# A transformer layer on eight cores: the feed-forward in pairs of tiles, seven half-depth products for eight

## Chip, cores and metric

The kernel runs on the eight cores of one Trainium2 chip. Each core computes one batch item, 2048 rows of 2048 features, and they exchange nothing. The metric is the time of one execution on the slowest core, in microseconds, as the median of several runs.

## What is computed

```python
x = x + layernorm(attn(layernorm(x), W_q, W_kv, W_o))    # 16 heads of 128
x = x + layernorm(ffn(layernorm(x), W, b, lora_A, lora_B, gate_w, gate_b))

# attn: q, kv = x W_q', x W_kv'; FFT over each head's 128 features, each spectrum
# scaled to length 1, kv summed over the rows so far, product, inverse FFT, times W_o'
# ffn, for each row of the normed x (D = O = 2048, E = 8 experts, R = 16, top 2):
base = x @ W.T + b
logits = x @ gate_w.T + gate_b
gates = softmax(top2(logits))
out = base + sum(gates[e] * (x @ lora_A[e].T) @ lora_B[e].T for e in top2)
```

## The kernel before

The program writes one stream of instructions for each engine by hand (`Lane`); what one lane needs of another it waits for by semaphore, and each lane works strictly in the order in which the Python calls stand. The order of those calls is thus the schedule. `dve` is VectorE, `act` ScalarE, `pe` TensorE, `sp` the queue of SyncE from which most transfers start, `pool` GpSimd's.

The rows are cut into 16 tiles of 128. The first half of the time is the attention's projections and spectra, and stays as it is. Then comes a loop over the 16 tiles: `out_mm` multiplies by `W_o` (64 matmuls of 512 columns, sum over 16 chunks), `attn_norm` norms the result and adds x, and `next_norm` writes the normed rows of the tile as bf16 to `XN` (L700). `transpose_xn` has SP transpose `XN` by DMA into `VH` (L711), where chunk c of tile t lies at column c * 2048 + t * 128: all 16 tiles stay in SBUF. The next tile's L700 waits until that transpose has landed. In the same loop the pool queue loads the 16 chunks of the feed-forward's weight; chunks 14 and 15 come last, once tile 15 has begun.

The feed-forward takes one tile after the other. For each, `ffn_mm` (L835) multiplies 16 chunks into each of four PSUM banks of 512 columns, `lora_mm` (L842) adds one matmul for the experts, and `ffn_half` (L846) adds the bias on VectorE for two banks at a time and takes the statistics (L857). `lora_head` (L781) is sixteen narrow matmuls of 136 columns into bank 6, for gates and the experts' first factor, and then seven small steps on VectorE with one on ScalarE between, of which the last (L808) frees bank 6. `lora_turn` (L816) turns their result over by TensorE in bank 7 and copies it out by ScalarE. `ffn_norm` (L859) ends the tile: the rest of the statistics, two small steps on ScalarE (`rstd`), the shift of the rows that were kept in `x1s` (L867), and the sum into `Y` (L870), which SP stores. Banks 0 to 5 serve as three pairs in turn. `last_tile_end` (L874) does the last tile in quarters.

## Time and profile before

| | us |
|---|---|
| median of three runs | 1015.45 |
| lowest and highest | 1014.9, 1016.09 |
| span of the profiled execution, slowest core | 1012.8 |
| spans of its eight cores | 1003.6 to 1012.8 |
| first matmul of the feed-forward, profiled core | 745.5 |
| period of a feed-forward tile | 15.67 |
| TensorE on the chain of work that ended last | 90% of the span |

The span runs from the first to the last instruction of the slowest core, in one profiled execution. The time of a run is a little longer than the span. PE is TensorE, PEld its loads of weights (the operand that stays), DVE VectorE, ACT ScalarE, SP SyncE. A busy share is an average over stages; what a stage is bound by shows in its own window.

### The profile page before, as it was taken

The numbers are of one execution on the slowest core, as the hardware profiler recorded it, in microseconds if no ns is written. First come the engines' busy times: TensorE is split into PE (matmuls) and PEld (weight loads), VectorE is DVE, ScalarE is ACT, GpSimd is POOL, SyncE is SP. The second block draws the span as 40 slices with busy tenths as digits, with TensorE's granted clock in tenths as the row PEclk, the third lists the DMA queues.
The fourth block names the chain that finished last, engine by engine and source line by source line (L and its number), as shares of the span: only waits on it lengthen the run. The fifth ranks groups of instructions, "written<-read, shape, count | busy, mean of one in ns | idle before, by whom it ended". The sixth has DMA issues, their size and how long they took to land.

```text
span 1012.8 us, 14429 instructions; the slowest of 8 cores (1003.6 to 1012.8 us)
## 1 busy us (share of the span) xinstructions
PE 990.4 (98%) x5272; PEld 478.8 (47%) x5272; DVE 590.6 (58%) x850; ACT 340.2 (34%) x569; POOL 59.3 (6%) x114
## 2 busy tenths in 40 slices
PE   7989999999999999999999999999989999999996
PEld 6444444444444444444444444444435444444442
DVE  2134765445554456555467687676665656557565
ACT  4245766766667755656330000000000000000001
POOL 7000000000000000000001000000000000000000
PEclk9999999999999999999999999999989999999999
DMA  9996455664555322220085999998994233132222
GB/s 128 163 168 109 79 97 97 107 109 85 91 110 105 65 41 42 42 39 4 14 307 108 125 167 181 181 130 148 171 211 112 94 116 122 66 125 94 94 104 84
DMA packets 66822, 112.26 MB, mean 111 GB/s; under 512 B 37312, under 2 KB 45504, under 8 KB 64192
## 3 DMA queue, kind: packets, MB, share of 16 engines
q0 software_dynamic: 15840, 51.42, 33.8%
q1 hardware_dynamic: 50912, 59.91, 20.6%
q8 instruction: 43, 0.70, 0.3%
q14 instruction: 27, 0.22, 0.1%
HBM read 120.79 MB, written 33.55 MB: 152 GB/s over the span
## 4 chain that ended last, share of the span: by engine, by line
PE 90%; DMA 6%; DVE 1%; issue 1%; POOL 1%; DVEq 1%; ACT 0%; ACTq 0%; POOLq 0%; SPq 0%
PE PS L364 43%; PE PS L835 22%; PE PS L650 16%; PE PS L298 3%; DMA XT<-xt 2%; DMA XT<-wt 2%; PE PS L787 1%; DMA VH<-WK 1%; PE PS L403 1%; PE PS L842 1%; PE PS L322 1%; DMA x1s<-WK 1%; DVEq L81 0%; POOL WK L98 0%; DVE WK L684 0%
## 5 line engine op out<-in xcount | busy, mean ns | idle before, releaser
L364 PE MATMUL PS<-XT,WK 128*128 128x512 bf16 x2048 | 481.6, 379 | 2.4 <-DMA XT<-xt 2.4
L364 PEld LDWEIGHTS PS<-XT,WK 128*128 128x128 bf16 x2048 | 195.9, 98 | 220.3 <-issue 5.2
L650 PE MATMUL PS<-XT,VH 128*128 128x512 bf16 x1024 | 221.3, 379 | 0.0
L835 PE MATMUL PS<-WK,VH 128*128 128x512 bf16 x896 | 206.6, 382 | 0.0
L650 PEld LDWEIGHTS PS<-XT,VH 128*128 128x128 bf16 x1024 | 100.2, 98 | 120.8
L835 PEld LDWEIGHTS PS<-WK,VH 128*128 128x128 bf16 x896 | 87.1, 99 | 102.0 <-issue 3.6
L396 DVE TENSOR_TENSOR WK<-WK 128x1024 bf16<-128x1024 bf16 x60 | 41.5, 692 | 152.5 <-ACT WK L388 152.5
L662 ACT ACTIVATE SM<-SM 128x1 f32<-128x1 f32 x48 | 14.1, 295 | 260.8 <-DVE SM L698 109.8
L280 ACT ACTIVATE WK<-PS 128x512 bf16<-128x512 f32 x116 | 68.0, 591 | 58.5 <-PE PS L298 57.1
L388 ACT ACTIVATE WK<-PS 128x1024 bf16<-128x1024 f32 x60 | 61.4, 1024 | 35.2 <-PE PS L364 31.6
L851 DVE TENSOR_TENSOR XT<-PS,XT 128x1024 f32<-128x1024 f32 x31 | 38.0, 1224 | 51.7 <-PE PS L818 47.6
L412 ACT ACTIVATE WK<-PS 128x512 f32<-128x512 f32 x64 | 38.2, 598 | 77.1 <-PE PS L403 76.0
L259 ACT ACTIVATE WK<-WK 128x2048 bf16<-128x2048 bf16 x32 | 60.9, 1903 | 9.7 <-DMA WK<-wkv 8.2
L429 DVE TENSOR_TENSOR_SCAN WK<-WK,SM 128x2048 bf16<-128x2048 bf16 x14 | 61.9, 4425 | 1.2
L298 PEld LDWEIGHTS PS<-PHIT,WK 128*128 128x128 bf16 x512 | 38.0, 99 | 30.2 <-issue 5.0
L672 DVE BATCH_NORM_STATS2 SM<-PS 128x6 f32<-128x512 f32 x64 | 40.7, 686 | 18.8 <-PE PS L650 18.8
L298 PE MATMUL PS<-PHIT,WK 128*128 128x128 bf16 x512 | 47.4, 221 | 3.9 <-DVE WK L263 3.5
L422 DVE TENSOR_TENSOR WK<-WK 128x1024 bf16<-128x1024 bf16 x60 | 41.1, 686 | 13.8 <-ACT WK L415 13.8
L280 ACT ACTIVATE VH<-PS 128x512 bf16<-128x512 f32 x64 | 37.8, 591 | 33.2 <-PE PS L322 32.3
L261 DVE TENSOR_SCALAR SM<-SM 128x1 f32<-128x1 f32 x32 | 4.9, 154 | 71.8 <-ACT WK L259 71.1
L415 ACT ACTIVATE WK<-WK 128x512 bf16<-128x512 f32 x64 | 40.4, 631 | 8.6
L800 ACT ACTIVATE SM<-SM 128x8 f32<-128x8 f32 x16 | 4.8, 301 | 114.1 <-DVE SM L798 114.1
(79 smaller groups left out, 668.9 us busy)
## 6 DMA issues: line engine op xcount, KB each, us to landing
out<-XT SPq DMA_DIRECT2D x15, 1024.0 KB, 4.7
WK<-wkv POOLq DMA_DIRECT2D x16, 512.0 KB, 6.0
WK<-wq POOLq DMA_DIRECT2D x16, 512.0 KB, 6.5
WK<-wot POOLq DMA_DIRECT2D x16, 512.0 KB, 7.9
wos<-VH SPq DMA_DIRECT2D x32, 256.0 KB, 8.6
XT<-wos SPq DMA_DIRECT2D x4, 2048.0 KB, 9.0
WK<-x POOLq DMA_DIRECT2D x16, 512.0 KB, 7.6
x1s<-WK SPq DMA_DIRECT2D x16, 512.0 KB, 8.4
```

The costliest lines, as they stand in the source:

```text
L259: t_sum = act.mark(lambda e: e.activation(RAW[i], RAW[i], AF.Identity, accum_out=SUM[k]))
L280: tok = act.mark(lambda e: e.activation(dst, src, AF.Identity))
L298: return e.matmul(bank(b, k * 128, (k + 1) * 128), RAW[i][:, c * 128:(c + 1) * 128], PHIT[:, :], start=True, stop=True)
L364: return e.matmul(bank(bk + r), WF[s % 3][:, c * 256 + r * 128:c * 256 + (r + 1) * 128], XT[:, b * 8192 + c * 512:b * 8192 + (c + 1) * 512 ...
L388: evac_tok[i] = act.mark(lambda e: e.activation(dst, src, AF.Identity))
L396: dve.do(lambda e: e.tensor_mul(sq.rearrange("p (r t) -> p r t", r=2), src, src))
L415: inv_tok[i] = act.mark(lambda e: e.activation(INV[i % 2], LNT[i % 2], AF.Exp, scale=-0.5))
L422: inv_free[i % 2] = dve.mark(lambda e: e.tensor_mul(t, t, inv))
L429: tok = dve.mark(lambda e: e.tensor_tensor_scan(KC[:, r * 2048:(r + 1) * 2048], spec(2 * p)[:, r * 2048:(r + 1) * 2048], zb, 0.0, ALU.add, ...
L650: return e.matmul(bank(bk), VH[:, c * 2048 + t * 128:c * 2048 + (t + 1) * 128], XT[:, nn * 8192 + c * 512:nn * 8192 + (c + 1) * 512], star ...
L672: dve.do(lambda e, nn=nn: e.bn_stats(ST[:, 6 * nn:6 * nn + 6], bank(ybank(t, nn))))
L835: pe.do(lambda e, c=c: e.matmul(bank(bk), VH[:, c * 2048 + t * 128:c * 2048 + (t + 1) * 128], wchunk(c, nn * 512, (nn + 1) * 512), start=( ...
```

## The change

Two tiles of rows, X1 and X2, are split in depth (chunks 0 to 7 and 8 to 15), and 1024 columns of the weight are split in two parts of 512, in depth likewise. The four blocks of the result then come from seven products of half depth (8 matmuls each) in place of eight. Tiles 0 and 1 are computed as before, tiles 2 to 15 in seven pairs, each pair in two halves n of 1024 columns.

- `weight_sum`: five sums or differences of weight blocks for each n, once, on VectorE: ten calls of three instructions. They lie in `XT`, where `W_o` was, or in place.
- `row_sum`: five sums or differences of row blocks for each pair, on VectorE.
- For each (pair, n): `stage_a` products 5 and 2, a negated copy by ScalarE; `seed` writes their combination into a third bank on VectorE; `stage_b` adds product 3 and product 4 onto the banks of 5 and 2, and VectorE moves both out with the bias; `stage_c` adds product 1 onto the seeded bank, which ScalarE copies to a fourth; `stage_d` adds products 7 and 6 onto these two, and VectorE adds the blocks of `stage_b` and takes the statistics. The experts' matmul goes along with products 3, 4, 7, 6; for 7 and 6 with the difference of both tiles' turned factors (`pair_turns`).
- Only four tiles' transposed rows are resident. `next_norm` of tiles 4 to 15 has SP store the rows to DRAM (`xn`); `refill` transposes them from there, two tiles per pair.
- The shift of the kept rows goes to ScalarE (`shift_of`). `Y` has four buffers, in `VH`.
- The first two tiles' order is new: for tile 0 the chunks 0 to 13 of all four banks come before chunks 14 and 15. The last two tiles end together.

The diff, cut; blank lines left out. `take_pair` hands out the bank pairs 0-1, 2-3, 4-5 in turn; `plain_mm`, `plain_lora`, `plain_half` are `ffn_mm`, `lora_mm`, `ffn_half` for tiles 0 and 1; `mean_of` is the first part of `ffn_norm`, up to the scalars. After the loop the last pair runs in the same order without `lora_head`.

```diff
+    X1R = [WK[:, 32896 + i * 2048:32896 + (i + 1) * 2048] for i in range(3)]
+    Y = [VHF[:, 4 * k:4 * k + 4, 256:768] for k in range(4)]
...
-        dve.wait(t_rs3, xnt_ready.get(t - 1))
+        dve.wait(t_rs3, xn_free.get(t - 1))
...
+    def send_xn(t):
         sp.wait(xn_tok[t])
-        dst = VH.rearrange("p (c n) -> p c n", c=16)[:, :, t * 128:(t + 1) * 128]
-        l_xnt.count += 16
-        sp.do(lambda e: e.dma_start_transpose(dst, XN).then_inc(l_xnt.sem, 16))
-        xnt_ready[t] = (l_xnt.name, l_xnt.sem, l_xnt.count)
+        if t < RESIDENT:
+            transpose_into(t, XN)
+            xn_free[t] = xnt_ready[t]
+        else:
+            xn_stored[t] = xn_free[t] = l_xns.start(sp, xn_d.ap()[t * 128:(t + 1) * 128, :], XN)
...
     def lora_turn(t):
+        src = PSB[:, 7 * 1024 + (t % 2) * 128:7 * 1024 + (t % 2 + 1) * 128]
+        dst = TURN[(t // 2) % 2][t % 2]
         pe.wait(xas_tok[t], bank_free[7], t_ident)
-        xat_mm[t] = pe.mark(lambda e: e.transpose(PSB[:, 7 * 1024:7 * 1024 + 128], XAS[t % 2], IDENT[:, :]))
-        act.wait(xat_mm[t], lora_done.get(t - 2))
-        xat_ready[t] = bank_free[7] = act.mark(
-            lambda e: e.activation(XAST[t % 2], PSB[:, 7 * 1024:7 * 1024 + 128], AF.Identity))
+        xat_mm[t] = pe.mark(lambda e: e.transpose(src, XAS[t % 2], IDENT[:, :]))
+        act.wait(xat_mm[t], turn_free.get(t // 2 - 2))
+        turned[t] = bank_free[7] = act.mark(lambda e: e.activation(dst, src, AF.Identity))
...
+    def weight_sum(kind, n):
+        for a, b in SPANS:
+            if kind == 6:
+                args = (s_rows(6, a, b, n), w_rows(a, b, n, 0), w_rows(a, b, n, 1))
+                op = ALU.add
+            elif kind == 7:
+                args = (s_rows(7, a, b, n), w_rows(8 + a, 8 + b, n, 0), w_rows(8 + a, 8 + b, n, 1))
+                op = ALU.add
+            elif kind == 1:
+                args = (s_rows(1, a, b, n), w_rows(a, b, n, 0), w_rows(8 + a, 8 + b, n, 1))
+                op = ALU.add
+            elif kind == 3:
+                args = (w_rows(a, b, n, 1), w_rows(a, b, n, 1), w_rows(8 + a, 8 + b, n, 1))
+                op = ALU.subtract
+            else:
+                args = (w_rows(8 + a, 8 + b, n, 0), w_rows(8 + a, 8 + b, n, 0), w_rows(a, b, n, 0))
+                op = ALU.subtract
+            for c in range(a, b):
+                dve.wait(w_landed[c], w_landed[8 + c])
+            if kind in (3, 4):
+                dve.wait(f_tok[(1, 2 * n)], f_tok[(1, 2 * n + 1)])
+            wsum_tok[(kind, n)] = dve.mark(
+                lambda e, args=args, op=op: e.tensor_tensor(args[0], args[1], args[2], op))
...
+    def row_sum(p, kind):
+        t1, t2 = 2 * p, 2 * p + 1
+        a, b, op = {1: (xn_half(t1, 0), xn_half(t2, 1), ALU.add),
+                    2: (xn_half(t2, 0), xn_half(t2, 1), ALU.add),
+                    5: (xn_half(t1, 0), xn_half(t1, 1), ALU.add),
+                    6: (xn_half(t2, 0), xn_half(t1, 0), ALU.subtract),
+                    7: (xn_half(t1, 1), xn_half(t2, 1), ALU.subtract)}[kind]
+        dve.wait(xnt_ready[t1], xnt_ready[t2], asum_read.get(kind))
+        asum_tok[(p, kind)] = dve.mark(lambda e: e.tensor_tensor(ASUM[kind], a, b, op))
...
+    def product_of(p, n, kind, b, first, more=()):
+        if (p, kind) in asum_tok:
+            pe.wait(asum_tok[(p, kind)])
+        else:
+            pe.wait(xnt_ready[2 * p], xnt_ready[2 * p + 1])
+        if kind in (2, 5):
+            pe.wait(*[w_landed[c] for c in range(16)])
+        else:
+            pe.wait(wsum_tok[(kind, n)])
+        steps = [(left(p, kind, c), right(kind, n, c)) for c in range(8)] + list(more)
+        tok = None
+        for k, (l, r) in enumerate(steps):
+            def mm(e, k=k, l=l, r=r):
+                return e.matmul(bank(b), l, r, start=(first and k == 0), stop=(k == len(steps) - 1),
+                                skip_group_check=True)
+            tok = pe.mark(mm) if k == len(steps) - 1 else pe.do(mm)
+        asum_read[kind] = tok
+        return tok
...
+    def pair_turns(p):
+        x1, x2, d, nd = TURN[p % 2]
+        dve.wait(turned[2 * p], turned[2 * p + 1], turn_free.get(p - 2))
+        dve.do(lambda e: e.tensor_tensor(d, x1, x2, ALU.subtract))
+        turn_diff[p] = dve.mark(lambda e: e.tensor_tensor(nd, x2, x1, ALU.subtract))
+    def stage_a(p, n):
+        b = take_pair()
+        u = unit[(p, n)] = dict(s=b, r=b + 1)
+        pe.wait(bank_free[u["r"]])
+        m5 = product_of(p, n, 5, u["r"], True)
+        act.wait(m5, rc_read[0])
+        u["rc"] = act.mark(lambda e: e.activation(
+            RC, bank(u["r"]).rearrange("p (c n) -> p c n", c=8), AF.Identity, scale=-1.0))
+        pe.wait(bank_free[u["s"]])
+        u["m2"] = product_of(p, n, 2, u["s"], True)
...
+    def seed(p, n):
+        u = unit[(p, n)]
+        b = take_pair()
+        u["v"], u["v2"] = b, b + 1
+        dve.wait(u["rc"], u["m2"], bank_free[u["v"]])
+        u["seed"] = rc_read[0] = dve.mark(lambda e: e.tensor_tensor(
+            bank(u["v"]).rearrange("p (c n) -> p c n", c=8), RC,
+            bank(u["s"]).rearrange("p (c n) -> p c n", c=8), ALU.subtract))
+    def stage_b(p, n):
+        u = unit[(p, n)]
+        x1, x2, _, _ = TURN[p % 2]
+        pe.wait(u["rc"], turned[2 * p], turned[2 * p + 1], t_bbt)
+        u["c12"] = product_of(p, n, 3, u["r"], False, [(x1, b_part(n, 1))])
+        pe.wait(u["seed"])
+        u["c21"] = product_of(p, n, 4, u["s"], False, [(x2, b_part(n, 0))])
+        for key, t, k, b in (("c12", 2 * p, 1, "r"), ("c21", 2 * p + 1, 0, "s")):
+            dve.wait(u[key], t_bias, out_stored[t % 4])
+            bank_free[u[b]] = dve.mark(lambda e, t=t, k=k, b=u[b]: e.tensor_tensor(
+                y_part(t, n, k), bank(b), bias_part(n, k), ALU.add))
+    def stage_c(p, n):
+        u = unit[(p, n)]
+        pe.wait(u["seed"])
+        m1 = product_of(p, n, 1, u["v"], False)
+        act.wait(m1, bank_free[u["v2"]])
+        u["v2copy"] = act.mark(lambda e: e.activation(bank(u["v2"]), bank(u["v"]), AF.Identity))
+    y_done = {}
+    def stage_d(p, n, which=(7, 6)):
+        u = unit[(p, n)]
+        _, _, d, nd = TURN[p % 2]
+        for kind in which:
+            t, k, b, lo, c = ((2 * p, 0, u["v"], d, 2 * p + 1) if kind == 7 else
+                              (2 * p + 1, 1, u["v2"], nd, 2 * p))
+            pe.wait(u["v2copy"], turn_diff[p])
+            tok = product_of(p, n, kind, b, False, [(lo, b_part(n, k))])
+            if n == 1:
+                turn_free[p] = tok
+            dve.wait(tok)
+            other = y_part(c, n, k)
+            bank_free[b] = y_done[t] = dve.mark(lambda e, t=t, k=k, b=b, other=other: e.tensor_tensor(
+                y_part(t, n, k), bank(b), other, ALU.add))
+            stats(t, n)
...
+    def stats(t, n):
+        dve.drain()
+        for j in (2 * n, 2 * n + 1):
+            dve.do(lambda e, j=j: e.bn_stats(stat[t % 2][:, 6 * j:6 * j + 6], Y[t % 4][:, j, :]))
...
+    def finish(t):
+        y, x1 = Y[t % 4], X1R[t % 3].rearrange("p (j n) -> p j n", j=4)
+        dve.wait(x1_shifted[t])
+        x1r_free[t % 3] = tok = dve.mark(
+            lambda e: e.scalar_tensor_tensor(y, y, scal[t % 2][2], x1, ALU.mult, ALU.add))
+        sp.wait(tok)
+        out_stored[t % 4] = l_out[t % 4].start(
+            sp, out_d.ap()[t * 128:(t + 1) * 128, :].rearrange("p (j n) -> p j n", j=4), y)
+        if t + 3 < NT:
+            x1r_load(t + 3)
+    def refill(p):
+        for t in (2 * p + 4, 2 * p + 5):
+            if t >= NT:
+                continue
+            sp.wait(xn_stored[t], rows_read[p])
+            for kind in (1, 2, 5, 6, 7):
+                sp.wait(asum_tok.get((p, kind)))
+            transpose_into(t, xn_d.ap()[t * 128:(t + 1) * 128, :])
...
+    for nn in range(4):
+        plain_mm(0, nn, early)
+        if nn == 1:
+            lora_head(0)
+    lora_turn(0)
+    plain_mm(0, 0, late)
+    plain_mm(0, 1, late)
+    plain_lora(0, 0)
+    plain_lora(0, 1)
+    lora_head(1)
+    weight_sum(6, 0)
+    plain_half(0, 0)
+    plain_mm(0, 2, late)
+    plain_mm(0, 3, late)
+    plain_lora(0, 2)
+    plain_lora(0, 3)
+    lora_turn(1)
+    plain_half(0, 1)
+    mean_of(0)
+    weight_sum(7, 0)
+    plain_mm(1, 0, every)
+    plain_lora(1, 0)
+    plain_mm(1, 1, every)
+    plain_lora(1, 1)
+    shift_of(0)
+    weight_sum(1, 0)
+    row_sum(1, 2)
+    row_sum(1, 5)
+    plain_half(1, 0)
+    weight_sum(6, 1)
+    lora_head(2)
+    plain_mm(1, 2, every)
+    plain_lora(1, 2)
+    finish(0)
+    weight_sum(4, 0)
+    weight_sum(3, 0)
+    lora_head(3)
+    plain_mm(1, 3, every)
+    plain_lora(1, 3)
+    lora_turn(2)
+    lora_turn(3)
+    row_sum(1, 1)
+    LAST = NT // 2 - 1
+    for p in range(1, LAST):
+        q = p - 1
+        first = p == 1
+        stage_a(p, 0)
+        refill(q)
+        if first:
+            plain_half(1, 1)
+        pair_turns(p)
+        if not first:
+            row_sum(p, 1)
+        seed(p, 0)
+        if not first:
+            stage_d(q, 1)
+        row_sum(p, 7)
+        row_sum(p, 6)
+        if first:
+            mean_of(1)
+        else:
+            mean_of(2 * q)
+            mean_of(2 * q + 1)
+        stage_b(p, 0)
+        stage_c(p, 0)
+        if first:
+            weight_sum(1, 1)
+            weight_sum(7, 1)
+            weight_sum(4, 1)
+            weight_sum(3, 1)
+        lora_head(2 * p + 2)
+        stage_a(p, 1)
+        seed(p, 1)
+        if p + 1 <= LAST:
+            row_sum(p + 1, 2)
+            row_sum(p + 1, 5)
+        if not first:
+            shift_of(2 * q)
+        shift_of(2 * q + 1)
+        stage_d(p, 0)
+        if not first:
+            finish(2 * q)
+        lora_head(2 * p + 3)
+        finish(2 * q + 1)
+        stage_b(p, 1)
+        rows_read[p] = unit[(p, 1)]["c21"]
+        stage_c(p, 1)
+        lora_turn(2 * p + 2)
+        lora_turn(2 * p + 3)
...
+    s0 = last_finish(2 * p)
+    stage_d(p, 1, (6,))
+    s1 = last_finish(2 * p + 1)
+    last_store(2 * p, s0)
+    last_store(2 * p + 1, s1)
...
```

## Rows read from the trace of the kernel before

**Rows 1.** Spans and granted clocks: core, first to last instruction, mean clock.

```profile
core 3: 1012.8 us, clock 0.993
core 4: 1003.6 us, clock 0.998
```

**Rows 2.** The page's engines: busy us, share of the span, instructions.

```profile
PE 990.4 (98%) x5272; PEld 478.8 (47%) x5272; DVE 590.6 (58%) x850; ACT 340.2 (34%) x569; POOL 59.3 (6%) x114
```

**Rows 3.** Groups: names, shapes, count | busy us, mean ns | idle before.

```profile
L857 DVE BATCH_NORM_STATS2 SM<-XT 128x6 f32<-128x512 f32 x62 | 39.9, 685 | 2.8
...
L870 DVE SCALAR_TENSOR_TENSOR XT<-XT,SM 128x2048 f32<-128x2048 f32 x15 | 35.3, 2351 | 1.4
...
L882 DVE TENSOR_TENSOR XT<-PS,XT 128x512 f32<-128x512 f32 x2 | 1.4, 692 | 3.2 <-PE PS L842 3.2
...
L396 DVE TENSOR_TENSOR WK<-WK 128x1024 bf16<-128x1024 bf16 x60 | 41.5, 692 | 152.5 <-ACT WK L388 152.5
```

**Rows 4.** Order of time, one tile: start us, us, engine, line, what [idle before].

```profile
902.60 1.11 PE L787 MATMUL PS<-WK,VH 128*128 128x136 bf16 x16
...
902.93 1.23 DVE L851 TENSOR_TENSOR XT<-PS,XT 128x1024 f32<-128x1024 f32 x1 [0.26 <-PE PS L842]
...
904.25 1.28 DVE L857 BATCH_NORM_STATS2 SM<-XT 128x6 f32<-128x512 f32 x2
905.45 0.15 DVE L794 TENSOR_TENSOR SM<-PS,SM 128x8 f32<-128x8 f32 x1
...
907.12 0.35 DVE L808 SCALAR_TENSOR_TENSOR WK<-PS,SM 128x128 bf16<-128x128 f32 x1
...
910.88 0.22 PE L818 MATMUL PS<-IDENT,WK 128*128 128x128 bf16 x1
...
911.20 0.28 ACT L821 ACTIVATE WK<-PS 128x128 bf16<-128x128 bf16 x1 [4.72 <-PE PS L818]
...
913.83 0.27 DVE L862 BATCH_NORM_AGGREGATE SM<-SM 128x2 f32<-128x24 f32 x1
...
914.86 0.16 DVE L864 SCALAR_TENSOR_TENSOR SM<-SM 128x1 f32<-128x1 f32 x1 [0.77 <-ACT SM L664]
...
918.27 1.11 PE L787 MATMUL PS<-WK,VH 128*128 128x136 bf16 x16
```

**Rows 5.** Order of time on VectorE, in the attention part.

```profile
484.85 1.22 DVE L451 TENSOR_TENSOR VH<-WK 128x2048 bf16<-128x2048 bf16 x1
485.99 1.22 DVE L452 TENSOR_TENSOR VH<-WK 128x2048 bf16<-128x2048 bf16 x1
```

**Rows 6.** Order of time on TensorE where the feed-forward begins.

```profile
745.47 3.19 PE L835 MATMUL PS<-WK,VH 128*128 128x512 bf16 x14
...
750.61 0.38 PE L835 MATMUL PS<-XT,VH 128*128 128x512 bf16 x1 [1.96 <-DMA XT<-wt]
...
753.36 0.59 PE L835 MATMUL PS<-XT,VH 128*128 128x512 bf16 x1 [2.37 <-DMA XT<-wt]
...
753.74 5.77 PE L835 MATMUL PS<-WK,VH 128*128 128x512 bf16 x14
```

**Rows 7.** Windows: us, busy by engine; then TensorE clock, DMA share, GB/s.

```profile
757.00:759.00 2.00, 2.00 (x6) 0.74 (x5) 0.00 (x0) 0.00 (x0) 0.00 (x0) 0.51 1.01 389
885.00:917.00 32.00, 32.00 (x175) 15.62 (x174) 20.02 (x35) 2.16 (x8) 0.00 (x0) 1.00 0.29 99
```

**Rows 8.** Order of time on TensorE of core 4, the same place.

```profile
750.60 1.11 PE L787 MATMUL PS<-WK,VH 128*128 128x136 bf16 x16
```

**Rows 9.** Order of time on VectorE: the last of the attention part.

```profile
755.09 0.81 DVE L700 TENSOR_SCALAR WK<-WK,SM 128x2048 bf16<-128x2048 bf16 x1 [1.02 <-DMA VH<-WK]
```

**Rows 10.** Transposes of the normed rows (L711), from issue to landing.

```profile
DMA to landing us min/median/max: 4.3/7.3/16.2
```

**Rows 11.** Order of time: TensorE's last matmul, VectorE's last four operations.

```profile
1003.79 0.38 PE L842 MATMUL PS<-WK 128*128 128x512 bf16 x1
...
1007.61 2.74 DVE L898 SCALAR_TENSOR_TENSOR XT<-XT,SM 128x512 f32<-128x512 f32 x4
```

More of the change, by code:

```diff
@@ L191, in build_nc @@
     GR = SM[:, 114:115]
+    FNMR = [SM[:, 116 + i:117 + i] for i in range(2)]
     PS = nc.alloc_psum_tensor("PS", [128, 4096], F32)
@@ L770, in build_nc @@
             t_bias = l_bias.start(sp, BIAS, bias_d.ap())
-            sp.wait(y_tok[(15, 1)])
-            for k in range(3):
-                x1r_load(k)
         attn_norm(t)
@@ L777, in build_nc, with xn, xn_half @@
             x_load(t + 1)
-    xat_ready = {}
-    xat_mm = {}
+    for k in range(3):
+        x1r_load(k)
+    def xn(t, c):
+        return VH[:, c * 2048 + (t % RESIDENT) * 128:c * 2048 + (t % RESIDENT + 1) * 128]
+    def xn_half(t, hi):
+        return VHC[:, 8 * hi:8 * hi + 8, (t % RESIDENT) * 128:(t % RESIDENT + 1) * 128]
+    xas_tok = {}
+    turned = {}
+    turn_free = {}
     def lora_head(t):
@@ L786, in mm @@
             def mm(e, c=c):
[L787 removed]
+                return e.matmul(bank(6, 0, 136), xn(t, c),
                                 AGW[:, c * 136:(c + 1) * 136], start=(c == 0), stop=(c == NCH - 1))
@@ new lines, in build_nc @@
+    p, q = LAST, LAST - 1
+    stage_a(p, 0)
+    pair_turns(p)
+    row_sum(p, 1)
+    seed(p, 0)
+    stage_d(q, 1)
+    row_sum(p, 7)
+    row_sum(p, 6)
+    mean_of(2 * q)
+    mean_of(2 * q + 1)
+    stage_b(p, 0)
+    stage_c(p, 0)
+    stage_a(p, 1)
+    seed(p, 1)
+    shift_of(2 * q)
+    shift_of(2 * q + 1)
+    stage_d(p, 0, (7,))
+    finish(2 * q)
+    finish(2 * q + 1)
+    stage_b(p, 1)
+    stage_c(p, 1)
+    stage_d(p, 0, (6,))
+    stage_d(p, 1, (7,))
+    l_fin = [[Landing(nc, "fin%d%d" % (i, j)) for j in range(4)] for i in range(2)]
@@ new lines, in last_store @@
+    def last_store(t, shifted):
+        i = t % 2
+        rs = (RS, RS3)[i]
+        y, x1 = Y[t % 4], X1R[t % 3]
+        for j in range(4):
+            dve.wait(shifted[j])
+            tok = dve.mark(lambda e, j=j: e.scalar_tensor_tensor(
+                y[:, j, :], y[:, j, :], rs, x1[:, j * 512:(j + 1) * 512], ALU.mult, ALU.add))
+            sp.wait(tok)
+            final.append(l_fin[i][j].start(
+                sp, out_d.ap()[t * 128:(t + 1) * 128, j * 512:(j + 1) * 512], y[:, j, :]))
```

231 lines of the change are left out of this document (119 added, 112 removed).

## The prediction

> **What bounds the kernel now.** I read the spans of the cores first, then the shares of the engines, then the groups and the order of time of the feed-forward (from 745 us on). The profiled core is the slowest, 1012.8 us; core 4 needs 1003.6 [rows 1]. TensorE is busy 98% of the span and VectorE 58% [rows 2], so TensorE bounds. The reader should see the period of a tile there: the narrow matmuls of `lora_head` start at 902.60 and at 918.27, 15.67 us apart [rows 4]. That is 68 matmuls of 512 columns at 0.216 (14 take 3.19 us, the last one 0.38, so 2.81/13 [rows 6]) = 14.69, sixteen of 136 columns at 0.059 (0.89/15) = 0.95 [rows 4], and a turn. Nothing waits. VectorE's work for the tile is some 11.7 us: a half 2.52 (902.93 to 905.45), twice; `lora_head` 2.02 (905.45 to 907.47); the norm 1.19 to the shift's scalar (913.83 to 915.02) and about 3.3 behind it [rows 3, 4].
>
> One more place matters. On core 3 the first tile's matmuls wait 1.96 and 2.37 us for weight rows 14 and 15, and then 14 matmuls take 5.77 us instead of 3.19, at a granted clock of 0.51, which is the 1.2 GHz level [rows 6, 7]. On core 4 `lora_head(0)` starts at 750.60, with no gap ahead of it [rows 8]. That is most of the 9 us between the cores.
>
> The sum below is made against the profiled execution: its span is 1012.8, the median of three runs 1015.45, 2.65 more. I add the change of the span to the median.
>
> **Unit costs on VectorE**, start to start. Operations with no drain between them overlap by some 0.08 us: two bn_stats of 0.685 [rows 3] take 1.20 (904.25 to 905.45 [rows 4]); two bf16 additions of 2048 start 1.14 apart though each lasts 1.22 [rows 5]. So a bf16 addition of 1024 (0.692 [rows 3]), which is one `row_sum`, costs 0.61, and one `weight_sum` of 2048 + 1024 + 1024 costs 2.36. One step of `stage_d` is an f32 addition of 512 (0.69 [rows 3]), a drain 0.08 and two bn_stats 1.20: 1.97. The two additions of `stage_b` are 1.3, a `seed` 0.7, `mean_of` 1.19 and a drain, 1.25, `finish` 2.3 (2.351 [rows 3]), `lora_head` 2.0, the two turn differences 0.4 (between the 0.15 of 8 elements and the 0.35 of L808 [rows 4]). No row has a `seed`, which reads and writes PSUM, nor a sum over runs of 128; I take the rows of equal size. ScalarE gets two negated copies, two bank copies and two shifts per pair; it is busy for 2.16 of 32 us now [rows 7], so they lie beside the rest.
>
> **Part 1, seven products for eight.** A pair takes 2 x 7 x 8 + 8 = 120 wide matmuls instead of 136: 25.92 us. Two `lora_head` add 1.9. Beside that stands a new wait: the two `lora_turn` of a pair now follow each other, and the second needs bank 7, which ScalarE frees by its copy. Turn at 910.88, copy from 911.20 for 0.28 [rows 4], and some 0.1 back to TensorE: 0.7 us in which TensorE has nothing else queued. TensorE's period is 28.55 against 31.35, a gain of 2.8 for each of the pairs 2 to 6.
>
> VectorE in the same period: four steps of `stage_d` 7.9, `stage_b` twice 2.6, five row sums 3.05, differences 0.4, seeds 1.4, means 2.5, two `lora_head` 4.0, two `finish` 4.6 = 26.5 us. Its forced idle is about 1.5: for products 7 and 2, and at the first `lora_head`. It comes to about 28, within half a microsecond of TensorE. I take 28.55.
>
> **Part 2, the start.** TensorE begins at 745.47 [rows 6], VectorE is still in the norm of tile 15 until 755.9 [rows 9]. Now 56 early matmuls and one `lora_head` come first, to 758.5. The weights are there by 753.4 [rows 6], so the gap and its slow clock go, some 7 us on this core. Then VectorE sets the time. `lora_head(0)` is done at 757.9, and VectorE idles until `lora_head(1)` reaches it at 761.15 (turn and its copy 0.7, six matmuls 1.3 of which four lie beside the copy, 0.95, and 0.2 of hand-over behind the 0.2 that the last matmul takes). From there without a gap: `lora_head` 2.0, weight sum 2.4, two halves 5.0, mean 1.25, two weight sums 4.7, two row sums 1.2, half 2.5, weight sum 2.4, to 782.6; `lora_head(2)` to 784.6; `finish(0)`, two weight sums and `lora_head(3)` 9.05, to 793.65. TensorE is ready for `lora_head(3)` at 775.3, but bank 6 is freed only by `lora_head(2)` on VectorE, behind all that: 9.4 us of stall. After 17 more matmuls (789.3) the last turn waits for 793.65: 4.4 more. Pair 1 starts at 793.9.
>
> In pair 1 VectorE has four more weight sums ahead of `lora_head(4)`: row sum, half and differences to 797.2, seed at 797.7, two row sums and the mean to 800.9, `stage_b` to 802.8, weight sums to 812.2, `lora_head(4)` to 814.2. TensorE wants `lora_head(5)` at 811.3 and waits 3.1 us. VectorE then has a seed, two row sums, two `stage_d` steps and `lora_head(5)`: 822.1. Pair 2 could start at 822.3. But after waits of 4.3 us in all the trace shows 14 matmuls at 0.40 each [rows 6], so the 3.1 us stall can cost TensorE 0 to 2.8 more, of which 0.7 is hidden. I take 1.4: 823.7. Five periods bring pair 7 to 966.5.
>
> **Part 3, the end.** In the last pair VectorE gets its first `stage_d` step at 18.6 (85 matmuls, 18.4, and a hand-over), and then has four such steps 7.9, two `finish` 4.6, `stage_b` 1.3, two means 2.5, 0.3 behind ScalarE's shifts, and the sums for eight stores at 0.68 (four take 2.74 now [rows 11]), 5.45: 40.6. The last landing takes 2.4, as now (1007.61 + 2.74 to 1012.8 [rows 1, 11]). That is 43.0: 966.5 + 43.0 = 1009.5. From TensorE's last matmul to the end it is 13 us, against 8.8 now (1003.79 + 0.2 to 1012.8 [rows 1, 11]): 4 us given back.
>
> **Part 4, the normed rows.** Twelve transposes leave the stage before; stores of the same rows take their place on SP's queue. TensorE waits for neither there, so I cost that at nothing; its cover is TensorE's own work, and it would cost only if a store landed later than the transpose did. They return as two transposes per pair in `refill`, queued on SP ahead of the pair's stores and row loads. Transposes landed 4.3, 7.3, 16.2 us after issue (least, median, most) [rows 10]. They can start some 2.5 us before the next pair's first matmul. The first tile is wanted 13 us into that pair by `lora_head`, the second at 18.5 by a row sum: two medians in a row land at 12. Hidden.
>
> The change of the span is 1009.5 - 1012.8 = -3.3, so 1012.2 us.
>
> **Against a rule.** The rows show overlap: 1.20 us for two operations of 0.685 [rows 3, 4]. The Trainium skill's page "VectorE: DVE Perf Modes", section "The DRAIN you can't avoid", says that the next operation does not start until the pipe is empty, and that chaining without semaphores saves nothing. By that rule the sum would be that of rival A. The trace disagrees for this kernel's undrained operations; the new ones mostly carry waits, which no row here isolates.
>
> **The rivals.**
> - A, VectorE's operations do not overlap where each has a wait of its own. A weight sum then costs 2.85, and each other one 0.16 more (its overlap, and the 0.08 that stands behind a drain), of which a pair has about seven: 5 us over ten weight sums, 2 us on the other work of the start, 1 us in the tail. VectorE's period becomes 29.1 instead of 28.55, 2.8 over five pairs. End +11: 1023. It decides as soon as VectorE's work in a pair passes 28.5 us. Against it the overlap above; for it that the margin is 0.5 us.
> - B, transposes out of DRAM come late. For it: 16.2 us was seen. Against it: this stage's transfers fill 0.29 of the DMA engines [rows 7]. It decides when two in a row need over 23 us (18.5 + 2.5 and VectorE's 2 us of idle). At 13 us each it costs 3 us in each of six pairs: 1030.
> - C, sums over runs of 128 elements at one element per cycle: 0.53 more for each of 35 row sums. VectorE's period is 30.7: about 1025.
> - D, no low clock after the stalls (-1.4) and turns without a wait (-0.6 per pair, -3): 1007.8. It needs VectorE at under 28 us.
>
> **How the numbers follow.** Forecast 0.55 (1008 to 1017), A 0.17, B 0.10, C 0.06, D 0.12. Within 0.2%, about what a measurement can tell from no change, is 1013.4 to 1017.5. Faster: D and two thirds of the forecast, 0.49. Same: the rest of it and an edge of A, 0.22. Slower 0.29. The forecast's own range is 1008 to 1017; that for 8 in 10 reaches down to D and up to A: 1007 to 1024.
>
> **What would show it.** Right: the slowest core no longer waits for weight rows; TensorE waits 9 us at `lora_head(3)`, 4 at the turn behind it, 3 at `lora_head(5)`; pairs 2 to 6 take 28.5 us with 0.7 at the second turn; the last matmul lies 13 us ahead of the end. Wrong: pairs of 29 us or more ended by VectorE (A, C) or by a transpose (B), a start stage whose stalls sum to under 12 us, or matmuls that are not spaced 0.216.

## The result, and the profile after

The changed kernel takes 1017.99 us, median of 13 runs, against 1015.45: a ratio of 1.0034 [1.0022, 1.0047]. It is slower by 0.34%, some 3.4 us. In some runs one half of the chip is slower, whatever the kernel (three of these 13, four of 13 of the kernel before); such runs are in the medians, here and below, but not in the ratios, so where the two disagree the ratio counts. The forecast was 1012.2, 3.3 us faster. The profiled execution took 1016.39 us; its slowest core, core 3, spans 1014.8 us where the kernel before spans 1012.8 [rows 1], and the fastest now needs 6 us more than then.

The lines on the cores, from the view of the cores, and the line of the engines' shares, from the page:

```profile
core 3: 1014.8 us, clock 0.984
core 4: 1010.3 us, clock 0.990
core 7: 1009.7 us, clock 0.989
...
PE 969.7 (96%) x5160; PEld 468.7 (46%) x5160; DVE 634.5 (63%) x957; ACT 385.7 (38%) x616; POOL 59.6 (6%) x114
```

TensorE has lost two points of its share and VectorE gained five [rows 2]. Fewer matmuls, but also idle time where there was none. The view of TensorE's waits names it (microseconds in total, times, longest; only the lines of the feed-forward):

```profile
PE PS L819 <- DVE WK L840: 12.0, 2, 9.8
PE PS L852 <- ACT WK L854: 5.7, 6, 1.0
...
PE PS L852 <- DVE WK L840: 2.6, 2, 1.6
...
PE PS L819 <- DMA VH<-xn: 0.2, 1, 0.2
```

L819 is `lora_head`'s narrow matmuls and L852 the turn; L840 is the last VectorE step of `lora_head`, which frees bank 6, and L854 ScalarE's copy, which frees bank 7. No wait for weight rows is left [rows 6 had 1.96 and 2.37 us]. A wait is counted from the end of the matmul before it; since matmuls start 0.216 us apart but the last one lasts 0.38, each wait costs 0.16 more than it shows. In order of time on TensorE (start, duration, and the idle time ahead with what ended it):

```profile
747.13 6.21 PE L1105 MATMUL PS<-WK,VH 128*128 128x512 bf16 x28
...
786.89 1.97 PE L819 MATMUL PS<-WK,VH 128*128 128x136 bf16 x16 [9.80 <-DVE WK L840]
788.66 4.94 PE L1105 MATMUL PS<-WK,VH 128*128 128x512 bf16 x14
...
795.88 0.22 PE L852 MATMUL PS<-IDENT,WK 128*128 128x128 bf16 x1 [1.58 <-DVE WK L840]
795.93 1.24 PE L955 MATMUL PS<-WK,VH 128*128 128x512 bf16 x5
...
815.69 1.63 PE L819 MATMUL PS<-WK,VH 128*128 128x136 bf16 x16 [2.24 <-DVE WK L840]
817.11 3.08 PE L955 MATMUL PS<-WK,VH 128*128 128x512 bf16 x8
...
825.08 0.22 PE L852 MATMUL PS<-IDENT,WK 128*128 128x128 bf16 x1 [0.95 <-ACT WK L854]
...
854.10 0.22 PE L852 MATMUL PS<-IDENT,WK 128*128 128x128 bf16 x1 [0.95 <-ACT WK L854]
...
867.49 1.11 PE L819 MATMUL PS<-WK,VH 128*128 128x136 bf16 x16 [0.22 <-DMA VH<-xn]
...
969.47 0.22 PE L852 MATMUL PS<-IDENT,WK 128*128 128x128 bf16 x1
970.64 0.22 PE L852 MATMUL PS<-IDENT,WK 128*128 128x128 bf16 x1 [0.95 <-ACT WK L854]
...
1000.26 0.38 PE L955 MATMUL PS<-WK,BONES 128*128 128x512 bf16 x1
```

The lines show three parts of the feed-forward: a start with three waits for VectorE (to 795.93; the first, 0.99 us at the turn of tile 1, is not among the lines), pair 1 with a fourth (to 825.08), then pairs of 29.1 us (from the turn at 825.08 to that at 970.64 are five: 145.56 / 5), and an end of 14.2 us behind the last matmul (1000.26 + 0.38 to 1014.8).

Two windows of the same core (busy time and count of each engine, granted clock, DMA share, GB/s) show a stretch behind the long wait and one whole pair:

```profile
786.00:789.00 3.00, 2.11 (x17) 1.95 (x18) 2.85 (x6) 0.00 (x0) 0.00 (x0) 0.50 0.02 5
854.00:883.00 29.00, 28.23 (x154) 13.61 (x154) 22.08 (x46) 7.84 (x13) 0.00 (x0) 1.00 0.58 141
```

In the pair TensorE is busy for 28.23 of 29 us, VectorE for 22.08.

### The profile page after: what moved, and what is told of

Read it like the earlier page. It is cut to its first block, busy times and chain, and to the rows that moved or that the text cites. A ratio compares the mean times of both kernels' runs of the same rounds, so it can differ in the third digit from the quotient of the medians.

```text
span 1014.8 us, 14516 instructions; the slowest of 8 cores (1009.7 to 1014.8 us)
## 1 busy us (share of the span) xinstructions
PE 969.7 (96%) x5160; PEld 468.7 (46%) x5160; DVE 634.5 (63%) x957; ACT 385.7 (38%) x616; POOL 59.6 (6%) x114
## 4 chain that ended last, share of the span: by engine, by line
PE 84%; DMA 6%; DVE 5%; issue 2%; DVEq 1%; ACT 1%; SPq 0%; ACTq 0%; POOLq 0%
PE PS L373 41%; PE PS L659 22%; PE PS L955 13%; DMA WK<-wkv 5%; PE PS L307 3%; PE PS L331 1%; PE PS L412 1%; PE PS L1105 1%; DVEq L81 1%; PE PS L819 1%; DMA VH<-xn 1%; DVE VH L1075 1%; DVE XT L905 1%; DVE WK L905 1%; DVE SM L1051 0%
## 5 line engine op out<-in xcount | busy, mean ns | idle before, releaser
L659 PE MATMUL PS<-XT,VH 128*128 128x512 bf16 x1024 | 221.3, 379 | 0.0
L659 PEld LDWEIGHTS PS<-XT,VH 128*128 128x128 bf16 x1024 | 100.2, 98 | 120.8
L955 PE MATMUL PS<-XT,VH 128*128 128x512 bf16 x392 | 95.9, 379 | 0.0
L955 PE MATMUL PS<-WK,VH 128*128 128x512 bf16 x392 | 94.8, 383 | 0.0
L397 ACT ACTIVATE WK<-PS 128x1024 bf16<-128x1024 f32 x60 | 61.4, 1024 | 35.0 <-PE PS L373 31.5
L955 PEld LDWEIGHTS PS<-XT,VH 128*128 128x128 bf16 x392 | 38.3, 98 | 46.3
L955 PEld LDWEIGHTS PS<-WK,VH 128*128 128x128 bf16 x392 | 37.9, 99 | 42.7 <-issue 1.6
L307 PEld LDWEIGHTS PS<-PHIT,WK 128*128 128x128 bf16 x512 | 38.2, 99 | 31.9 <-issue 6.9
```

Of the source, the lines that this page charges most:

```text
L307: return e.matmul(bank(b, k * 128, (k + 1) * 128), RAW[i][:, c * 128:(c + 1) * 128], PHIT[:, :], start=True, stop=True)
L397: evac_tok[i] = act.mark(lambda e: e.activation(dst, src, AF.Identity))
L659: return e.matmul(bank(bk), VH[:, c * 2048 + t * 128:c * 2048 + (t + 1) * 128], XT[:, nn * 8192 + c * 512:nn * 8192 + (c + 1) * 512], star ...
L955: return e.matmul(bank(b), l, r, start=(first and k == 0), stop=(k == len(steps) - 1), skip_group_check=True)
```

## The experiments

The theory under test is called W in the expectations: the time is lost to what VectorE must do before it can free bank 6 at the start, the sums of weights above all, and to the second turn of each pair, and what is won at the first tile comes from the new order of its matmuls alone. All ratios are to the kernel before, timed on the same chip.

**The order of the first tile alone.** The kernel before, with the early matmuls of tile 0 put first and `lora_head(1)` moved behind them; no product is saved.

```diff
-    ffn_mm(0, 0, every)
-    ffn_mm(0, 1, every)
-    lora_head(0)
-    ffn_mm(0, 2, every)
-    ffn_mm(0, 3, every)
-    lora_head(1)
+    for nn in range(4):
+        ffn_mm(0, nn, early)
+        if nn == 1:
+            lora_head(0)
     lora_turn(0)
-    ffn_mm(1, 0, every[:8])
+    for nn in range(4):
+        ffn_mm(0, nn, late)
...
     ffn_half(0, 0)
+    lora_head(1)
...
```

> The kernel before with one part of the change alone: for tile 0 the chunks 0 to 13 of all four banks come ahead of chunks 14 and 15. Everything else as before, eight products. Theory W: the wait of 4.3 us for the last weight rows and the 2.8 us at 1.2 GHz behind it go on the odd cores, the slowest core then runs as core 4 does: 1006 to 1009. Then the part of the gain that I gave to the start belongs to this reorder, not to the products, and the products alone cost 9 to 12 us. Rival S (the slowest core is slow for what happens ahead of the feed-forward): 1013 to 1015.

Measured: 1008.79 against 1015.09, ratio 0.9938 [0.9925, 0.9951]. TensorE, on core 3, its slowest:

```profile
746.85 6.21 PE L835 MATMUL PS<-WK,VH 128*128 128x512 bf16 x28
...
997.69 0.38 PE L842 MATMUL PS<-WK 128*128 128x512 bf16 x1
```

No wait stands between these two lines, and the span is 1006.9: the feed-forward takes 260.05 us, and 267.7 in the changed kernel (747.13 to 1014.8). So the reorder is worth 6.3 us by itself, and the rest of the change, whose seven products save 112 wide matmuls (24.2 us), costs some 9 us over it (9.7 by the ratios). This is also the quickest kernel of the study that computes the whole layer.

**No sums of weights.** The products read weights that were never summed; all else stays, so the output isn't the layer's.

```diff
-            wsum_tok[(kind, n)] = dve.mark(
-                lambda e, args=args, op=op: e.tensor_tensor(args[0], args[1], args[2], op))
+            wsum_tok[(kind, n)] = None
```

> The changed kernel without the thirty instructions of the ten weight sums (left out of the computation; products 1, 3, 4, 6 and 7 multiply what lies in those places). VectorE has 23.6 us less to do between 762 and 815 us. Theory W (VectorE's work sets the start, 12 us of waits at lora_head and 3 to 4 at the slow clock behind them): pair 2 begins 11 to 13 us earlier, total about 1006. Rival O (the waits come from the order of the narrow matmuls and the single bank 6, not from the amount of work): under 5 us, since lora_head(2) still stands behind both halves, the mean and the row sums.

Measured: 1002.07, ratio 0.9871 [0.9856, 0.9885], 16 us less than the changed kernel. TensorE's waits:

```profile
PE PS L852 <- ACT WK L854: 6.2, 7, 1.0
PE PS L819 <- DMA VH<-xn: 2.2, 2, 1.9
PE PS L819 <- DVE WK L840: 1.1, 1, 1.1
```

The 12.0 us at L819 have become 1.1. The waits for ScalarE stay, which is what W says of the pairs. Rival O, with under 5 us, is out. The time is also lower than W's 1006: W had pair 2 begin 11 to 13 us earlier, and it begins 16.5 earlier, 61.5 us behind the first matmul of the feed-forward (744.47 to 805.97) instead of 78.0. That is what the waits (12.0 - 1.1, and 2.6 - 1.0 at L852) and the low clock behind them (4.3 us in the changed kernel, see below) come to, 16.8.

**Row sums twice over.** Sums 6 and 7 of each pair are computed once more into spare space, 1.2 us more of VectorE per pair.

```diff
+        if kind in (6, 7):
+            spare = VHC[:, 8 * (kind - 6):8 * (kind - 6) + 8, 1920:2048]
+            dve.do(lambda e: e.tensor_tensor(spare, a, b, op))
         asum_tok[(p, kind)] = dve.mark(lambda e: e.tensor_tensor(ASUM[kind], a, b, op))
```

> The changed kernel with row sums 7 and 6 of each pair computed twice, the second copy to an unused place: 1.2 us more of VectorE's work in each pair, nothing else. Theory W (pairs bound by TensorE and the turn; VectorE idles some 3 us per pair, of which 1.35 ahead of the second seed): 0 to 1.5 us more in all, pairs stay at 29.0 to 29.2. Rival V (VectorE bounds the pairs): 1.2 us more in each of seven pairs, 7 to 8 us, about 1026.

Measured: 1020.25, ratio 1.0040 [1.0025, 1.0056], against 1.0034 for the changed kernel: 0.6 us, within both intervals. The wait for L854 is 5.7 us in six again, and the last pairs take 29.0 us (turns at 943.07 and 972.08). VectorE has slack in a pair; it doesn't set the period, and rival V is out. In pair 1, where VectorE has the sums of weights, it has none: the wait at `lora_head(5)` is 3.35 us there instead of 2.24.

**The turns apart.** The first turn of a pair moves ahead of three products (3, 4 and 1), so that ScalarE's copy of it lies beside their 26 matmuls.

```diff
         finish(2 * q + 1)
+        lora_turn(2 * p + 2)
         stage_b(p, 1)
         rows_read[p] = unit[(p, 1)]["c21"]
         stage_c(p, 1)
-        lora_turn(2 * p + 2)
         lora_turn(2 * p + 3)
```

> The changed kernel, but the first of a pair's two turns is issued ahead of stage_b of the second half instead of right ahead of the second turn; its input is ready by then. The trace of the changed kernel has 0.95 us of idle TensorE at the second turn in each pair, ended by ScalarE's copy of the first, which itself stands behind a bank copy of 0.58 us. Theory W: that idle goes, VectorE's lora_head becomes the next to be late at 0.1 to 0.3 us, pairs of 28.2, 4 to 5.5 us less in all, 1013. Rival V (VectorE bounds the pair): 0 to 2 us less.

Measured: 1012.68, ratio 0.9988 [0.9973, 1.0003], 5.3 us less than the changed kernel by the medians, 4.7 by the ratios. The wait for L854 is gone; one for a transpose has grown:

```profile
PE PS L819 <- DVE WK L840: 12.0, 2, 9.8
PE PS L852 <- DVE WK L840: 2.9, 2, 1.9
PE PS L819 <- DMA VH<-xn: 2.8, 2, 2.2
...
866.62 1.11 PE L819 MATMUL PS<-WK,VH 128*128 128x136 bf16 x16 [2.17 <-DMA VH<-xn]
```

So the turns' price is some 5.7 us, of which part is given back to a transpose that had been just in time. V, with 0 to 2 us, is out here too.

**Five of the sums on GpSimd.** The sums for the second half of the columns leave VectorE. Each sum, on either engine, now also waits for the last product with `W_o`.

```diff
+    def weight_sum(kind, n, lane=None):
+        lane = lane or dve
+        lane.wait(y_tok[(15, 3)])
...
-    weight_sum(6, 1)
+    for kind in (1, 6, 7):
+        weight_sum(kind, 1, pool)
     lora_head(2)
...
-            weight_sum(1, 1)
-            weight_sum(7, 1)
-            weight_sum(4, 1)
-            weight_sum(3, 1)
+            weight_sum(3, 1, pool)
+            weight_sum(4, 1, pool)
```

> The changed kernel with the five weight sums of the second half (n = 1) on GpSimd, which is idle in the feed-forward, instead of VectorE. VectorE has 11.8 us less to do at the start (2.4 ahead of lora_head(2), 9.4 ahead of lora_head(4)). Theory W: the wait at lora_head(3) falls from 9.8 to about 7.4, that at lora_head(5) (2.2 us, with the slow clock behind it) goes; 5 to 7 us less, about 1012. Rival G (the two engines slow each other down at SBUF, or GpSimd's sums take over 10 us each and arrive after product 3 wants them): the same time or more, 1018 to 1025, and VectorE's bf16 additions longer than 1.22 us per 2048 while GpSimd works.

Measured: 1028.2, ratio 1.0137 [1.0116, 1.0159], 10 us more than the changed kernel. Rival G has the direction, and the time lies above even its 1018 to 1025. Of its two mechanisms it is the first, the engines slowing each other: TensorE never waits for GpSimd, but for VectorE 8.1, 7.2, 4.0 and 3.3 us. In order of time, of VectorE and of GpSimd:

```profile
798.63 4.04 DVE L834 SCALAR_TENSOR_TENSOR SM<-SM 128x8 f32<-128x8 f32 x1 [0.50 <-ACT SM L832]
...
805.19 1.21 DVE L1120 TENSOR_TENSOR VH<-PS,XT 128x1024 f32<-128x1024 f32 x1
...
807.70 3.66 DVE L980 TENSOR_TENSOR PSI<-WK,PHIT 128x128 bf16<-128x128 bf16 x1
...
798.60 6.12 POOL L906 TENSOR_TENSOR WK<-WK 128x2048 bf16<-128x2048 bf16 x2 [26.85 <-PE PS L852]
804.68 2.58 POOL L906 TENSOR_TENSOR WK<-WK,XT 128x1024 bf16<-128x1024 bf16 x1
```

The step on eight elements takes 0.23 us in the changed kernel and 4.04 here, beside an addition of GpSimd that lasts 4.05. An addition with one input in PSUM (L1120) is not held up: it takes its 1.21 us beside GpSimd's sum. The work of 11.8 us (five sums at 2.36) has left VectorE, and VectorE stands still for it instead. The Trainium skill's page "SBUF — State Buffer", section "SBUF: two separate sides", says that the two share a pair of ports by an exclusive lock: a GpSimd operation, or a VectorE operation with two SBUF inputs, that starts first has the pair for its whole instruction, and the other blocks. The trace agrees, 4.04 against 0.23.

**Heads ahead of the sums.** `lora_head(2)` and `lora_head(3)` go before the sums of weights, with the same work in all.

```diff
     plain_half(0, 1)
+    lora_head(2)
     mean_of(0)
     weight_sum(7, 0)
...
     plain_lora(1, 1)
+    lora_head(3)
     shift_of(0)
...
-    lora_head(2)
...
-    lora_head(3)
...
```

> The changed kernel with the calls of lora_head(2) and lora_head(3) moved ahead, so that their steps on VectorE stand before most weight sums. The amount of work is the same, only its order changes. Rival O (the 9.8 us are a matter of order: bank 6 is freed late because lora_head(2) stands behind the sums): those 9.8 and the 1.6 at the turn go, 8 to 12 us less, 1008. Theory W (VectorE has 61 us of work between lora_head(1) and the end of lora_head(5), whatever the order, against 50 of TensorE): the wait moves to the products that need the sums, and pair 2 begins within 3 us of where it does now: 1015 to 1018.

Measured: 1016.77, ratio 1.0026 [1.0011, 1.0042], 1.1 us less (0.8 by the ratios). Rival O, with 8 to 12 us, is out. The wait has moved to the first product that reads a sum of weights (L905):

```profile
793.66 2.72 PE L955 MATMUL PS<-WK,VH 128*128 128x512 bf16 x6 [8.17 <-DVE WK L905]
```

It is the amount of VectorE's work before that product, not its order.

**Copies in place of transposes.** From here on each kernel moves the normed rows by plain copies of the same bytes to the same place, and does not turn them over, so its output isn't the layer's. The first two are the early order and the changed kernel with this edit alone (in the first, `XN` for `src`).

```diff
-        sp.do(lambda e: e.dma_start_transpose(dst, src).then_inc(land.sem, 16))
+        sp.do(lambda e: e.dma_start(dst, src.rearrange("p (c n) -> p c n", c=16)).then_inc(land.sem, 16))
```

> The kernel before with the early order of tile 0, and with plain DMA copies of the same bytes, 256 at a time, where the transposes of the normed rows were (the turning-over itself is left out of the computation). It is the baseline for the three runs beside it. TensorE and VectorE have the same instructions, so both theories expect about 1008.8 as with transposes, if the copies land within the 11 us that a tile leaves; 1000 to 1012.

Measured: 1008.19, ratio 0.9938 [0.9917, 0.9959], as with transposes.

> The changed kernel with plain copies, 256 bytes at a time, in place of every transpose of the normed rows, out of SBUF and out of DRAM (left out: the turning-over). Theory W (engines, not transfers, set the time): about 1018, and 8 to 10 us over the early order with copies, the same waits of 9.8, 1.6 and 2.2 us and six of 0.95. Rival T (part of the loss is the transposes out of DRAM): 3 us or more below 1018, with no wait for the rows.

Measured: 1017.2, ratio 1.0017 [1.0004, 1.0030]; TensorE's waits are 12.0, 5.7, 2.6 and 0.4 us, as before the edit (there 0.2 for the last). By the ratios the changed kernel is 8.0 us above the early order, with transposes it was 9.7. The 1.7 us between them are under the 3 us of rival T, and no more than the intervals leave. The copies out of DRAM are not quicker either (the twelve land after 10.6 us by the median, the transposes after 5.2), so the run shows that turning the rows over is not where the time goes; it does not take the transfers away.

**Heads first and turns apart, together** (the edits of the two runs above, on the kernel with copies).

> The changed kernel with plain copies for the transposes (left out: the turning-over), with the heads of tiles 2 and 3 first and with the two turns of a pair apart, both at once. Alone, with transposes, they gave 1.1 and 5.3 us. Theory W (two separate places): they add up, 6 to 7 us below the changed kernel with copies. Rival V (with the turn's wait gone VectorE bounds the pairs and absorbs what the start gives): 5 us below or less.

Measured: 1011.16, ratio 0.9982 [0.9970, 0.9995]. By the medians it is 6.0 us below the changed kernel with copies, by the ratios, which count here, 3.6, where the two alone gave 0.8 and 4.7. That is less than W's 6 to 7 and within rival V's 5 or less, so the time does not tell them apart. The trace speaks against V's mechanism: behind pair 1 TensorE never waits for VectorE, though three times for a copy out of DRAM (1.7 us in all). Whether the two gains add up in full is open. The wait of 8.2 us for L905 stays.

**Seven products for half of the columns.** Only the columns 0 to 1023 go through the seven products; the others keep their plain matmuls (`side_mm`), placed between. The heads of tiles 2 and 3 are first, the turns of a pair apart and `finish` earlier in it, and the last tile ends in quarters. Five sums of weights fall away, and plain work lies beside those that stay.

```diff
+            side_half(2 * q + 1)
...
-            weight_sum(1, 1)
-            weight_sum(7, 1)
-            weight_sum(4, 1)
-            weight_sum(3, 1)
...
+        side_mm(2 * p)
+        side_half(2 * p)
...
+            side_mm(2 * p + 1, (0,))
...
+            side_mm(2 * p + 1, (1,))
...
```

> A version of my own, with plain copies for the transposes as beside it (left out: the turning-over): seven products only for the first 1024 columns (n = 0) of each pair, eight for the other 1024. Five weight sums instead of ten, the heads of tiles 2 and 3 ahead of the sums, the two turns of a pair apart, the refill no longer behind a waiting store, the last tile ended in quarters as before. TensorE saves 56 matmuls, 12.1 us, of the 260.0 us of the feed-forward with the early order alone; VectorE has some 25 us of work in pairs of 29.7. Theory W (the full version loses by VectorE's work at the start, the turns and the tail): 2 to 4 us of waits in pair 1, nothing in the later pairs, 6 to 9 us below the early order with copies. Rival P (seven products lose by something in each product, such as seeded banks or matmuls slower out of summed weights): no faster than the early order with copies, and idle TensorE between the products of every pair.

Measured: 1006.65, ratio 0.9925 [0.9901, 0.9949], only 1.5 us below the early order with copies (1.3 by the ratios, which their intervals don't tell from none), where 6 to 9 were expected. Its pairs are what they should be, 29.74 us from turn to turn (six, 814.71 to 963.46 in five steps), with no idle TensorE; a window of 30 us:

```profile
820.00:850.00 30.00, 30.00 (x165) 14.61 (x164) 22.11 (x43) 7.02 (x12) 0.00 (x0) 1.00 0.55 142
...
990.24 2.35 DVE L1075 SCALAR_TENSOR_TENSOR VH<-VH,SM,WK 128x2048 f32<-128x2048 f32 x1 [2.25 <-ACT WK L1069]
992.51 0.68 DVE L1243 TENSOR_TENSOR VH<-PS,XT 128x512 f32<-128x512 f32 x1
...
997.56 2.74 DVE L1254 SCALAR_TENSOR_TENSOR VH<-VH,SM,WK 128x512 f32<-128x512 f32 x4 [0.97 <-ACT WK L1252]
```

Rival P, a loss in each product with idle TensorE between the products of every pair, falls. The gain went to the two ends: 5.0 us of waits in the start (2.1, 1.1, 0.8, 0.5, 0.5), and 13.5 us behind the last matmul (990.92 + 0.38 to 1004.8) where the early order has 8.8. The first two lines of VectorE show the end: a whole sum of the tile before (L1075), itself late by 2.25 us for ScalarE's shift, stands ahead of the first of the last two banks. 56 matmuls fewer are 12.1 us; less 5.0, 4.7 and 1.0 (0.16 for each of six waits), 1.4 are left, as the ratios have it.

**The same, its end in quarters.** The last two tiles are finished quarter by quarter, each bank taken as it is done. The diff, cut, is against the kernel just above.

```diff
-    finish(t)
...
+    last_bank(t, 0)
+    finish_quarter(u, 0, s_u)
+    finish_quarter(u, 1, s_u)
+    last_bank(t, 1)
```

> The half-seven version with copies once more (left out: the turning-over of the rows), only its end changed: tile 14's last sums and stores go in quarters around the two last banks of tile 15, instead of in one operation of 2.35 us ahead of them. In the run before, TensorE's last matmul lay 13.5 us ahead of the end, against 8.8 in the kernel before; VectorE took the first of the last two banks at 992.5, 5 us after it was ready. Theory W (the end is VectorE's queue): last matmul to end 9 to 10 us, 3.5 to 4.5 us less, 1002 to 1003. Rival D (the end is the landing of the stores, which are slower out of this layout): under 1.5 us less, about 1005.5.

Measured: 1003.62, ratio 0.9894 [0.9877, 0.9910], 3.0 us less. The end is 11.0 us (990.72 + 0.38 to 1002.1), not 9 to 10:

```profile
994.91 2.74 DVE L1243 SCALAR_TENSOR_TENSOR VH<-VH,SM,WK 128x512 f32<-128x512 f32 x4 [0.31 <-ACT WK L1236]
...
989.92 8.14 SPq L98 DMA_DIRECT2D out<-VH  x8
```

VectorE is done at 997.65; the last of eight stores, which SP issues one after the other, lands 4.4 us later. So the time lies between W and rival D, which had under 1.5 us less and put the end down to slow landings. Against the early order with copies this is 4.6 us less in time, with intervals that don't meet: a kernel with seven products for half of the columns, half of the sums, the heads first, the turns apart and this end pays. No run tells which of these it needs, and with transposes back in it is untried.

## Why the prediction failed, and where it held

The profiled span was to be 1009.5 and is 1014.8. Of the 5.3 us, 1.7 are the later start of the feed-forward on this core (747.13 instead of 745.47). No step of the sum is about it. The start lies between 743.4 and 747.1 on the eight cores, and at 746.85 on core 3 of the early order, whose attention part is that of the kernel before; so it looks like spread between executions, though the change's stores of rows in that part are not ruled out. The other 3.6 are in the steps:

**The start held in sum.** Pair 1 begins 48.8 us behind the first matmul of the feed-forward (forecast 48.4) and pair 2 at 78.0 (78.2). The waits are where they were to be: 9.8 us at `lora_head(3)` (9.4), 2.2 at `lora_head(5)` (3.1). A third, 0.99 at the turn of tile 1, was not in the sum and cost nothing, since VectorE sets the time there. At the turn behind the long wait there are 1.6 instead of 4.4, since TensorE reached it late: behind the long wait the narrow matmuls took 1.97 us instead of 1.11, and 14 wide ones 4.94 instead of 3.19, at a granted clock of 0.50, the 1.2 GHz level. I had put the low clock behind the third wait only, at 1.4 us; it was 0.5 + 1.2 there (1.63 and 3.08 against 1.11 and 1.89).

**The term that failed is the second turn.** It was to cost 0.7 us. By TensorE's lines the first turn starts at 969.47 and the second at 970.64, 1.17 later. ScalarE, in order of time:

```profile
969.73 0.58 ACT L1022 ACTIVATE PS<-PS 128x512 f32<-128x512 f32 x1 [1.26 <-PE PS L852]
970.22 0.27 ACT L854 ACTIVATE WK<-PS 128x128 bf16<-128x128 bf16 x1
```

ScalarE's copy of a whole bank (L1022, `stage_c` of the product just ended) stands ahead of its copy of the turn. I had read 2.16 of 32 us busy [rows 7] and let ScalarE's new work "lie beside the rest"; a busy share doesn't tell whether two short operations meet in one hand-over. That is 0.47 more in each pair, 2.4 in five. With a late transpose (0.22 by the view, 0.39 with the 0.16 that each wait hides) it is nearly all of 145.56 - 142.75 = 2.8. The run with the turns apart shows that the hand-over costs the time; how much of it is the bank copy's is read from the lines above, and no run takes that copy away alone.

**Part 4's cover was misplaced.** The transposes were to start 2.5 us ahead of the next pair's first matmul. SP's queue:

```profile
855.26 0.55 SPq L98 DMA_DIRECT2D out<-VH  x1
855.86 0.61 SPq L98 DMA_DIRECT2D WK<-x1s  x1
856.56 10.70 SPq L724 DMA_TRANSPOSE VH<-xn  x2
```

They are issued from 856.56 on, 2.4 us after that pair's first matmul (the turn at 854.10), behind a store that waits for the last `finish`; the prediction had them ahead of the pair's stores and loads. The first lands 10.8 us later, at 867.4, where the median of the twelve is 5.2. That store (1 MB) and the load behind it (0.5 MB) were issued just before and took 6.5 and 8.4 us to land themselves. `lora_head` wants the first transpose 13 us into the pair, at 867.3. It is 0.2 us late, and costs little only because the start lay just near enough; a shorter pair uncovers it, as the run with the turns apart shows (2.17).

**The end.** VectorE's work behind pair 7's turn was to be 40.6 us and is 40.7 (970.69 to 1006.00 + 5.38). The last landing takes 3.4 instead of 2.4, and that is the 1.1 missed here. Why it does is not shown. There are eight stores now where four were [rows 11], but the kernel with seven products for half of the columns ends with four and needs 4.5 (1000.30 to 1004.8), about what its version with eight needs, 4.4. The three share the new layout of `Y`, out of which SP issues a store in 0.55 us (855.26 above) instead of 0.34:

```profile
902.75 0.34 SPq L98 DMA_DIRECT2D out<-XT  x1
```

No run changes the layout alone.

**The rivals.** A (no overlap of operations with waits of their own) is out. VectorE's lines for two sums of weights and two row sums, and for two additions of `stage_b`:

```profile
773.99 1.82 DVE L905 TENSOR_TENSOR XT<-WK 128x2048 bf16<-128x2048 bf16 x2
775.72 0.68 DVE L905 TENSOR_TENSOR XT<-XT 128x1024 bf16<-128x1024 bf16 x1
776.33 1.82 DVE L905 TENSOR_TENSOR XT<-WK 128x2048 bf16<-128x2048 bf16 x2
...
778.66 1.28 DVE L932 TENSOR_TENSOR VH<-VH 128x1024 bf16<-128x1024 bf16 x2
...
971.64 1.28 DVE L1014 TENSOR_TENSOR VH<-PS,XT 128x512 f32<-128x512 f32 x2
```

One sum begins 2.34 us after the other; 2.36 was the forecast, 2.85 the rival's. These sums, though, issue no wait: `Lane.wait` leaves out what the engine has already waited for, and the first sum has waited for all the weight rows. So the words of the prediction that the new operations mostly carry waits are wrong for them. The last line is what tests A: the second addition of `stage_b` waits for product 4 by itself, and the two, 0.68 each, still take 1.28. The Trainium skill's page "VectorE: DVE Perf Modes", section "The DRAIN you can't avoid", says that the next operation does not start until the pipe is empty, but adds that one which is not held starts earlier; by these lines the operations here are of the second kind, with a wait of their own or without. C is out by the line of L932: two sums over runs of 128 elements in 1.28 us. B is out: 0.2 us in all. D is out: the clock fell twice, as written above, and the turns wait.

**Where the expected gain went.** Against the early order (267.7 to 260.05) the 24.2 us of saved matmuls are lost so: TensorE's waits 20.5 (12.0, 5.7, 2.6, 0.2), the low clock behind them 4.3 (0.86 and 1.75, 0.52 and 1.19), the end 5.3 (14.2 and 8.8). That is 30.1 of 24.2 + 7.65 = 31.9; the other 1.8 is the 0.16 that each of the eleven waits hides. The sums of weights, with the waits and the clock that hang on them, are the largest part: without them 16 us return. The prediction had these terms, some of them too small, but set them against a kernel that loses some 7 us to the wait for weight rows on this core, and so booked the reorder's gain as the products'. What the two add to was then a difference of small size, -3.3; the misses in the steps, 3.6 us, used it up, and the later start did the rest. The mechanism of the start was right in its sum, that of the pairs in its kind. The chance of 0.49 for faster leaned on that sum; its own range, 1008 to 1017, left out 1017.99, and only that of 8 in 10 holds it.

## What to carry to other kernels

Price every hand-over in a period by what its engine has queued at that moment: ScalarE, busy for 7.84 of 29 us in a pair, still put a 0.58 us copy between two turns, six times. When a change brings a new order and new arithmetic together, price the order alone first, for here it alone was 6.3 us faster and the whole slower. Fixed work that an algorithm needs once (ten sums of weights) costs most at a start where its engine is already the one waited for; half of the algorithm with half of that work, and with its hand-overs and its end mended, did better than either whole, in kernels that copy the rows without turning them over.
